# Byte addresses for expert weights on TensorE, made in a batch ahead of each group of products

### What does this kernel compute?

```python
x = x + xattn(layernorm(x), ctx, Wq, bq, Wkv, bkv, Wo, bo)   # x: 2 x 1024 x 256, ctx: 2 x 154 x 256, 16 heads, ALiBi bias
x = x + ffn(layernorm(x), Wg, bg, W1, b1, W2, b2)

def ffn(x, Wg, bg, W1, b1, W2, b2):                          # W1: 8 x 256 x 1024, W2: 8 x 1024 x 256
    gate_scores = softmax(x @ Wg + bg)
    topk_scores, topk_idx = top_k(gate_scores, 2)
    topk_scores = topk_scores / (sum(topk_scores) + 1e-08)
    combine_w = einsum('bsk,bske->bse', topk_scores, one_hot(topk_idx, 8))
    output = 0
    for e in range(8):
        h = gelu(x @ W1[e] + b1[e])
        output += (h @ W2[e] + b2[e]) * combine_w[..., e:e+1]
    return output
```

### What was edited?

`weights` now views the weights as bytes and cuts the address into a part that depends on the expert and a constant; `w1_of` and `w2_of` pick the constant part in bytes and give the slice its type again. `up_addresses` and `down_addresses` lower the four addresses of w1 and the one of w2 of a group before its products are emitted; before, each was lowered with its first product.

```diff
--- before.py
+++ after.py
@@ -158,7 +158,7 @@
 
 
 def program(nc, x, w1, w2, bias2, pack_a, wq, pack_v, pack_o, b_qk, c32_in, c16_in, kink_in, ids_in, q_rows, k_row, out):
-    f32, f16, i32, u32 = mybir.dt.float32, mybir.dt.float16, mybir.dt.int32, mybir.dt.uint32
+    f32, f16, i32, u32, u8 = mybir.dt.float32, mybir.dt.float16, mybir.dt.int32, mybir.dt.uint32, mybir.dt.uint8
     ALU = mybir.AluOpType
     ACT = mybir.ActivationFunctionType
     AX = mybir.AxisListType
@@ -1536,7 +1536,7 @@
                 c8 = 4 * m + f
                 for c in range(DC):
                     for a, z in THREE:
-                        last = mm(h_ps[par][m][:, f * P:(f + 1) * P], w1e[:, a, c * F + c8 * P:c * F + (c8 + 1) * P],
+                        last = mm(h_ps[par][m][:, f * P:(f + 1) * P], w1_of(w1e, a, c, c8),
                                   xT[t % 4][:, (2 * z + c) * P:(2 * z + c + 1) * P],
                                   c == 0 and (a, z) == (0, 0), c == 1 and (a, z) == (1, 0))
                 if f == 3:
@@ -1548,8 +1548,8 @@
                     wait(pe, s.yb_d, 2 * (t - 1))
                 if f == 0:
                     pe.wait_ge(s.hh_lo, k + 1)
-                mm(y_ps[par], hh_[par][:, 0, c * P:(c + 1) * P], w2e[:, 2 * c * D:2 * (c + 1) * D], c == 0, False)
-                last = mm(y_ps[par][:, 0:D], hh_[par][:, 1, c * P:(c + 1) * P], w2e[:, 2 * c * D:(2 * c + 1) * D], False, c == FC - 1)
+                mm(y_ps[par], hh_[par][:, 0, c * P:(c + 1) * P], w2_of(w2e, c, 0, 0, 2 * D), c == 0, False)
+                last = mm(y_ps[par][:, 0:D], hh_[par][:, 1, c * P:(c + 1) * P], w2_of(w2e, c, 0, 0, D), False, c == FC - 1)
                 if c == FC - 1:
                     last.then_inc(s.y_ps_d, 1)
 
@@ -1580,19 +1580,36 @@
             def weights(place):
 
                 value_, k = place
-                return wts.rearrange("p e a k -> p (e a k)").rearrange("p (n s) -> p n s", s=8192 >> (3 * k))[
-                    :, ds(value_, E ** k), :].rearrange("p n s -> p (n s)").rearrange("p (a k) -> p a k", a=4)
+                return wts.rearrange("p e a k -> p (e a k)").bitcast(u8).rearrange("p (n s) -> p n s", s=16384 >> (3 * k))[
+                    :, ds(value_, E ** k), :].rearrange("p n s -> p (n s)")
+
+            def w1_of(w, a, c, c8):
+                first = 4096 * a + 2 * (c * F + c8 * P)
+                return w[:, first:first + 2 * P].bitcast(f16)
+
+            def w2_of(w, c, a, d, n):
+                first = 8192 + 2 * ((2 * c + a) * D + d)
+                return w[:, first:first + 2 * n].bitcast(f16)
 
             def second(k):
-                return weights(e[k // 2])[:, 2:4, :].rearrange("p a k -> p (a k)")
+                return weights(e[k // 2])
+
+            def up_addresses(k, f):
+                for c in range(DC):
+                    for a in range(2):
+                        pe.lower_ap(w1_of(weights(e[k // 2]), a, c, 4 * (k % 2) + f), for_matmul_weights=True)
+
+            def down_addresses(k, f):
+                pe.lower_ap(w2_of(weights(e[k // 2]), 4 * (k % 2) + f, 0, 0, D))
 
             e = masked(experts(pe, 0))
             turn(NT - 1)
             for n in range(NSTAGE):
                 pe.wait_ge(S[f"w_lo{n}"], (UNITS - 2 - n + NSTAGE - 1) // NSTAGE)
 
-            w1e = weights(e[0])[:, 0:2, :]
+            w1e = weights(e[0])
             for f in range(4):
+                up_addresses(0, f)
                 up(0, f, w1e)
             output_turned(NT - 1)
             second_turned(NT - 2)
@@ -1606,10 +1623,14 @@
                         pe.wait_ge(S[f"w_lo{place_of(u)}"], use_of(u) + 1)
                 ahead, here = k < 2 * NBLK, k >= 3 and k not in (2 * NBLK - 2, 2 * NBLK - 1)
                 if ahead and k > 0:
-                    w1e = weights(e[k // 2])[:, 0:2, :]
+                    w1e = weights(e[k // 2])
                 if here:
                     w2e = second(k - 3)
                 for f in range(4):
+                    if ahead and k > 0:
+                        up_addresses(k, f)
+                    if here:
+                        down_addresses(k - 3, f)
                     if ahead and k > 0:
                         up(k, f, w1e)
                     if here:
```

### What does the profiler show before the change?

One profiled execution on the slowest core, in us unless ns is written; L12 is line 12 of the kernel. 1 busy time (PEld: TensorE's weight loads), 2 busy tenths in 40 slices (PEclk: granted clock), 3 DMA queues, 4 the chain that ended last, 5 costly groups with the idle time before them and its releaser, 6 DMA issues.

```text
span 419.0 us, 15178 instructions
## 1 busy us (share of the span) xinstructions
PE 384.6 (92%) x4834; PEld 301.5 (72%) x4834; DVE 317.5 (76%) x989; ACT 217.8 (52%) x587; POOL 182.7 (44%) x273
## 2 busy tenths in 40 slices
PE   4679999987979999989999999998999999999991
PEld 3556777765758777777687777776877778787870
DVE  6477999995959887783879888876777777777773
ACT  2336787756748766664575444443444444444440
POOL 3300268874756766655355233222332333323333
PEclk9997999998969999999999999999999999999998
DMA  7648858775767974226334384334232233333320
GB/s 277 139 109 259 249 169 245 199 214 168 208 220 198 317 227 164 97 56 202 118 51 80 64 134 63 53 53 52 34 51 43 41 44 47 49 44 48 41 28 1
DMA packets 73441, 50.88 MB, mean 121 GB/s; under 512 B 48400, under 2 KB 67472, under 8 KB 73232
## 3 DMA queue, kind: packets, MB, share of 16 engines
q1 hardware_dynamic: 66168, 41.44, 37.4%
q0 software_dynamic: 7152, 8.47, 12.2%
q10 hardware_dynamic: 48, 0.01, 0.0%
HBM read 28.52 MB, written 17.37 MB: 110 GB/s over the span
## 4 chain that ended last, share of the span: by engine, by line
PE 45%; issue 3%; DVE 2%; DMA 1%; POOL 1%; ACT 1%; POOLq 1%; ACTq 0%; DVEq 0%
PE ps L1268 45%; DMA out<-stage,row_id 1%; DVE area L1183 1%; POOLq L652 0%; DVE area L1181 0%; ACT area L812 0%; POOL out L629 0%; POOL xlist L605 0%; ACT L822 0%; DVE st L978 0%; PE ps L1406 0%; DVE stage L1212 0%; ACTq L812 0%; DVE stage L1209 0%; DVE xn L859 0%
## 5 line engine op out<-in xcount | busy, mean ns | idle before, releaser
L1268 PEld LDWEIGHTS ps<-stage,wts 128*128 x1872 | 131.0, 98 | 40.2 <-issue 1.6
L1268 PE MATMUL ps<-stage,wts 128*128 128x128 f16 x1872 | 155.1, 219 | 1.2 <-issue 1.2
L1268 PE MATMUL ps<-wts,area 128*128 x624 | 150.4, 327 | 0.1
L812 ACT ACTIVATE area<-ps,late 128x128 f32<-128x128 f32 x312 | 89.0, 370 | 114.4 <-PE ps L1268 114.3
L629 POOL DMA_INDIRECT out<-stage,row_id x39 | 66.7, 1709 | 132.1 <-DMA out<-stage,row_id 62.2
L1268 PE MATMUL ps<-area 128*128 128x128 f16 (+5 forms) x784 | 62.9, 231 | 7.0 <-DMA area<-qd 4.1
L1181 DVE TENSOR_SCALAR area<-area 128x512 f16<-128x512 f32 x78 | 33.8, 433 | 42.1 <-ACT area L812 40.5
L1268 PEld LDWEIGHTS ps<-area 128*128 128x128 f16 (+1 forms) x784 | 46.4, 103 | 19.3 <-issue 8.2
L929 DVE TENSOR_REDUCE mx<-ps 128x3 f32<-128x462 f32 (+1 forms) x96 | 53.1, 575 | 8.9 <-PE ps L1268 8.9
L1183 DVE SCALAR_TENSOR_TENSOR area<-area 128x512 f16<-128x512 f32 x78 | 54.9, 704 | 2.7
L675 ACT ACTIVATE area<-ps 128x512 f32<-128x512 f32 x80 | 46.6, 601 | 8.6 <-PE ps L1268 8.2
(11 more groups left out here) (131 smaller groups left out, 414.2 us busy)
## 6 DMA issues: line engine op xcount, KB each, us to landing
stage<-in_w SPq DMA_DIRECT2D x32, 512.0 KB, 5.6
area<-qd SPq DMA_DIRECT2D x16, 256.0 KB, 4.0
qd<-wts SPq DMA_DIRECT2D x48, 64.0 KB, 2.0
area<-in_x SPq DMA_DIRECT2D x16, 128.0 KB, 3.9
out<-area SPq DMA_DIRECT2D x16, 128.0 KB
xlist<-pad_rows SPq DMA_DIRECT2D x15, 130.0 KB, 3.5
area<-nbT SPq DMA_DIRECT2D x64, 1.0 KB
area<-in_b SPq DMA_DIRECT2D x1, 1024.0 KB, 8.7
```

Of the source, the lines that this page charges most:

```text
L812: last = nc.scalar.activation(h32[par][:, c * P:(c + 1) * P], h_ps[par][m][:, f * P:(f + 1) * P], ACT.Gelu_apprx_tanh, bias=b1T[:, ds(numb ...
L1268: return nc.tensor.matmul(out_, lhsT, rhs, start=start, stop=stop, skip_group_check=skip)
```

### How fast was the old version?

| | before |
|---|---|
| time, median of 3 | 422.7 us (418.4 to 422.77) |
| profiled execution, its time | 420.93 us |
| its span | 419.0 us |
| TensorE matmul busy | 384.6 us, 92% |
| TensorE weight load busy | 301.5 us, 72% |
| VectorE / ScalarE / GpSimd busy | 317.5 / 217.8 / 182.7 us |
| mean granted TensorE clock | 0.975 |
| products of `up` | 1872 |
| products of `down` | 624 |

### Faster or slower?

The edit saved 1.3% of the run time.

| | before | after |
|---|---|---|
| time, median of 18 | 420.01 us (414.59 to 424.61) | 416.49 us (409.9 to 478.15) |
| ratio, with its 95% interval | | 0.9872 [0.9834, 0.9911] |
| profiled execution, its time and span | 420.93, 419.0 us | 416.36, 414.4 us |
| instructions | 15178 | 13950 |

The medians of all executions are 3.5 us apart, 0.8%. The ratio, 1.3%, compares only executions within 1.5% of each kernel's shortest, which keeps 7 of the changed kernel's 18 (its shortest took 409.9 us) and leaves out the 478.15 us one, at a mean granted clock of 0.753.

What follows compares the result with a forecast made beforehand. The prediction took the expert stage to be bound by TensorE and the queue feeding it. Half of the excess back, 0.015 us x 312 = 4.7 us, from 422.7 us gave 418 us, range 410 to 426.

Steps and rivals of the forecast that it cites:

- Where the chain lies, and what bounds it: Expert stage, 207.9 to 398.2 us: chain almost only TensorE work, 45% of the span; TensorE and its feeding queue bound it.
- the excess per group: Expert stage: groups take 0.672 and 0.674 us, 0.033 us too long, fed by some five register operations of 46 ns.
- The longer group of 0.72 us: Weight queue: a group with more addresses, delayed between last w1 load and w2 loads, 0.49 us instead of 0.39.
- The floor: Expert-stage group: 1,536 columns at 2.4 GHz take 0.64 us, so about 10 us in 312 groups can be won.
- Half of the excess back: Expert stage: the change wins 0.015 us in each of 312 groups, 4.7 us, near 1.1%.
- The stall: Expert stage: the 1.2 us load of expert numbers was to stay, with nothing won there.
- five instructions of 46 ns one behind the other: Behind the w2 loads: all five register operations, 230 ns, fit in 0.27 us of cover.
- Its other reason: Weight queue: with register operations moved and a scaling taken out of each address, six w1 loads follow one another undisturbed.
- The way to the other side: Under the w2 products: five operations don't fit, 0.05 us lost per group, 438 us; slower by over 1% had chance 0.19.

### Why was the prediction right?

The prediction was 418 us with a range of 410 to 426, faster by 4.7 us or 1.1%, from a first median of 422.7 us. Over 18 executions the kernel before had 420.0 us and the changed kernel 416.5 us: faster by 0.8% by all medians, by 1.3% by the ratio, and by 4.9 us in the profiled expert stage.

**Main cause.** In the expert stage of the kernel before, the queue that hands TensorE its instructions was itself the limit, by a hair. Each of the five address instructions of a group of eight products took 0.124 us of the queue from one to the next, and with 0.055 us of masking and longer steps the queue needed 0.675 us for a group, where TensorE needs 0.660. TensorE went at the queue's pace (0.672 and 0.674 us a group), and the queue's lead was too short to hide a pause: 184 of 252 groups had their first w2 load start within 0.1 us of its own address. The change brought the queue's need well under TensorE's. The pace fell to 0.660 us a group, which gave 3.7 us, and the 1.2 us stall at the second load of expert numbers disappeared behind the queue's new lead: 4.9 us together. Three runs show the limit directly. With no addresses computed at all, the stage ran at 0.659 us a group, no faster than the changed kernel. With one of the five addresses of the kernel before taken away it took 416.9 us. With a sixth added it took 458.5 us instead of 421, at 0.796 us a group, where 6 x 0.124 + 0.055 gives 0.799.

**Where the chain lies, and what bounds it.** That almost nothing but TensorE's products stood on the chain, and that the excess per group came from register instructions in its queue, was right. The longer group of 0.72 us that the prediction read as one "with more addresses" has five like every other; its w2 address came late, since the queue took 0.278 us from the address instruction before it and not 0.124. What makes such longer steps is open.

**The floor.** The prediction took 1,536 columns at 2.4 GHz, 0.64 us, as the floor, and so an excess of 0.033 us and 10 us to win at most. The floor is 0.66 us. At full granted clock, the six w1 products of a group of the kernel before start from 320.926 us on and the 512-column product at 321.261 us, 0.0558 us for each of the six; the 256-column product follows after 0.216 us and the next group after another 0.109 us. That is 0.335 + 0.216 + 0.109 = 0.660 us. The Trainium skill, page "TensorE: Matmul & The Clock Gate", section "Wait — 56ns, not 53.3ns?", has a fixed part of about 2.5 ns in each warm product and 55.6 and 215.7 ns for 128 and 512 columns; the trace agrees, with 55.8 and 216 ns. An estimate by that rule, 0.640 us and eight times 2.5 ns, puts the floor at 0.66 us, as measured.

**The size.** "Half of the excess back, 0.015 us x 312 = 4.7 us" came out at 3.7 us. The excess was taken too large (0.033 us, where 0.013 us stood above the true floor) and the share that comes back too small (half, where all of it did), and these two errors nearly made up for each other: 0.015 us forecast, 0.013 us gained. The 312 groups were 281 in the steady stretches.

**The stall.** The prediction said that the 1.2 us load of expert numbers stays. The load does stay (1.53 us against 1.46), but it no longer stops TensorE: 0.03 us is left of 1.21. This 1.2 us is a term that the prediction put at nothing, and together with the 3.7 us it makes 4.9, beside the 4.7 forecast. That the sums agree so closely is luck: several terms were off, and they cancel.

**Why batching works.** The prediction expected five instructions of 46 ns one behind the other, 230 ns, hidden under the w2 products. The program packs them into one instruction of 64 ns for nearly every group. And the 46 ns of the record wasn't the price even before, since the queue spent 124 ns from one to the next. Its other reason, that register work between the w1 loads disturbs them, fell: with single additions left between the loads, five a group, the kernel took 416.2 us and the whole gain was there.

**The way to the other side.** "Five operations together don't fit under the w2 products, 438 us" was tried by keeping the five additions apart as five instructions ahead of each group: 417.3 us, no loss. They start 0.092 us apart and the queue needs about 0.5 us a group, and since it works ahead of TensorE (by 1.8 us at its load of expert numbers) they needn't fit under the two w2 products.

**Which half of the change did it.** Either one. Addresses from bytes without batching gave 416.2 us, batching without bytes 416.0 us, both together 416.5 us, and none of these differences is outside the noise. Bytes bring the queue from 0.675 to about 0.615 us a group, batching to 0.394 us, both to about 0.15 us, but below 0.66 there is nothing left to win.

### What carries over to other kernels?

Compare two needs: what TensorE wants for a group of products and what its queue wants to hand them out. While the second was lower here, address arithmetic was free whatever its form, and once it was higher, each register instruction cost its full step (0.11 to 0.12 us), so a saving is worth something only down to the crossing point. A queue close to that point also has little lead, so that one-time stalls show nearly in full (1.21 us of a load of 1.46 us here): look at how long before the engine runs dry the queue reached the instruction that stalls it. For the queue's need take the start-to-start steps of its register instructions in a stretch without rest, not their recorded durations, and see how many operations each of them holds. Then test it: one address more and one fewer tell a queue at its limit from one that TensorE holds up.

### What did the runs show of the hardware?

- A register instruction of three operations is recorded as 46 ns and took 124 ns of the queue, one of a single addition is recorded as 32 ns and took 112 ns, when each stood between products. Five single ones in a row, without products between them, were 92 ns apart. Instructions of six operations were recorded as 74 ns and started 132 ns apart. So an instruction cost far more than one operation more inside it (92 ns for one operation, 132 for six). Five additions packed into one instruction were recorded as 64 ns.
- Eight products themselves take little of the queue. Behind the load of expert numbers, with one packed instruction for a group, the queue of the changed kernel caught up with register instructions at 285.412, 285.569 and 285.712 us, 0.14 to 0.16 us for a whole group of eight products with its addresses.
- A queue with time to spare was between two and three groups ahead in the changed kernel: 1.8 us passed from its load of expert numbers until TensorE ran dry, which just covered a load of 1.53 us. In the eleven profiles that have this load it took 1.25 to 1.53 us.
- In the kernel before, no weight load of the steady stage started less than 0.095 us after the start of the register instruction that made its address.
- The change from harmless to costly is sharp. In the same form, five single additions a group cost nothing (182.43 us of steady stage, against 182.29 with none), six cost 21.5 us and seven 53.7 us.
